# Shares on the output: where a mixture-of-experts stage multiplies by its routing shares, and how far its down products trail its up products

## The chip, the cores and the metric

The kernel runs on one Trainium2 chip, on eight cores, as one program with different inputs for each core. A core has TensorE (PE in the profile, with its weight loads as PEld), VectorE (DVE), ScalarE (ACT), GpSimd (POOL) and SyncE (SP), which here issues all transfers. The engines run their own instruction streams and meet only at semaphores. The metric is the device time of the slowest core, in microseconds (us), lower is better. Times are medians over runs; the profile is of one execution, on its slowest core.

## What is computed

Two transformer-like layers on an input of 2 x 2048 tokens with 128 features. The first six parts of the work (a linear attention with its feed-forward net, a soft mixture of 32 experts, and a causal attention with eight heads) are the same in both kernels. The change lies in the last: a mixture of eight gated experts, of which each token uses the two with the largest router scores.

```python
logits = xf @ router_w.T
scores = jax.nn.softmax(logits, axis=-1)
topk_scores, topk_ids = jax.lax.top_k(scores, TOP_K)            # TOP_K = 2
topk_scores = topk_scores / topk_scores.sum(-1, keepdims=True)
cw = (jax.nn.one_hot(topk_ids, N_EXPERTS, dtype=xf.dtype) * topk_scores[..., None]).sum(1)

def body(acc, inputs):
    wg, wu, wd, w = inputs
    h = jax.nn.silu(xf @ wg) * (xf @ wu)                        # 128 -> 512
    acc = acc + w[:, None] * (h @ wd)                           # 512 -> 128
    return (acc, None)
...
x = x + gb * _L1_ffn_ref(h, ...)                                # gb: one number per feature
```

`w` is the share of an expert in each token, zero for six of the eight. It may be multiplied on the hidden values `h` or on the output `h @ wd`: the result is the same.

## The kernel before

Each of the eight cores owns 512 tokens in this stage. Features lie on the 128 partitions and tokens along the free dimension, so every tile is 128 x 512. All eight experts are computed densely for all tokens. An expert's 512 hidden features are four pieces of 128; the kernel runs over 32 chunks `n`, with expert `m = n // 4` and piece `c = n % 4`.

Products are made in a single-pass 32-bit format of lower precision (`F32R`). To keep precision, each operand is split into a first half (rounded to that format) and a second half (what is left), and a product is three matmuls: first with first, second with first, first with second. `WPART[0]` and `WPART[1]` are the halves of the weights, `FTPART` those of the tokens, `HPART` those of the hidden values. For seven of the eight experts the weights are split during the attention before this stage, since the ring `WPART` has seven places (`RING`); the eighth reuses the first expert's place, so its split has to stand within this stage.

A chunk passes through these steps (the names are of before):

- `up(n)` on TensorE: three matmuls for the gate into bank `n % 3`, three for the up product into bank `3 + n % 3` (L1798).
- ScalarE: `SILU` of the gate (L878).
- VectorE: `HS`, the up bank times `SILU` (L1361), into a ring of six (`HIDDEN`).
- GpSimd: `HW`, which is `HS` times `CWB[m]`, the expert's shares spread over the partitions (L651), into a ring of four (`WEIGHTED`).
- ScalarE: `HPART[0]`, a copy of `HW` rounded to `F32R` (L886), into a ring of four (`HALVED`).
- VectorE: `HPART[1]`, what is left of `HW` (L1368).
- `down(n)` on TensorE: three matmuls (L1809), all 96 of them into the one bank 7, which sums over all experts.

At the end VectorE multiplies bank 7 by the gate `MODC[:, 2:3]` and adds `XOT`, the tokens themselves (L1375), and SyncE sends `FTO` out in one transfer (L533).

The shares come from the router's logits: VectorE finds the two best of eight (`best_experts`) and works out their shares (`best_shares`), TensorE turns them (`turn_shares`, L1824), VectorE splits them into `CWT` (L1349, L1351), and for each expert one TensorE product with a matrix of ones and zeros spreads the row over all partitions into bank 6 (`shares`, L1819), which ScalarE copies to `CWB[m]` (L881). In the profile `HS` and `SILU` lie in `PROB`, `HW` in `SCRATCH`, `CWB` in `VQ`, and banks are named by pairs (`pair0` is banks 0 and 1).

The order on each engine is written out by hand, each engine in its own loop over `n`. `following(n, lag)` says which older chunks an engine handles in its turn `n`: ScalarE's first half follows five turns behind, VectorE's second half six, TensorE's `down` seven, and each lag shrinks by one at three turns:

```python
HI_LAG = 5
LO_LAG = 6
DOWN_LAG = 7
CAUGHT_UP = (12, 18, 30)
```

The eighth expert's weights are split in turn 13: VectorE casts all three parts (L1281), GpSimd subtracts three times (L633), both in between their chunks.

Of the kernel before, what the change touches and what calls it, by code (L numbers as in the profile page):

```python
# [7 lines left out]
ALU = mybir.AluOpType  # L8
# [13 lines left out]
P = 128  # L22
# [72 lines left out]
HI_LAG = 5  # L95
LO_LAG = 6
DOWN_LAG = 7
CAUGHT_UP = (12, 18, 30)


def following(n, lag, later=0):

    done = lambda n: max(0, n + 1 - lag + sum(n >= step + later for step in CAUGHT_UP))
    return range(done(n - 1), done(n))
# [9 lines left out]
WEIGHTED = 4  # L114
# [28 lines left out]
def build(nc, d, out):  # L143
    with ExitStack() as ctx:
# [124 lines left out]
        HW = SCRATCH[:, :].rearrange("p (r n) -> p r n", r=WEIGHTED)  # L269
# [112 lines left out]
        s_ot = sem("s_ot")  # L382
# [53 lines left out]
        s_wt = sem("s_wt")  # L436
        s_hhi = sem("s_hhi")
# [56 lines left out]
        SHARES_AT = {2: (0,), 3: (1,), 4: (2,)} | {FC * (m - 1) + 1: (m,) for m in range(3, E1)}  # L494
# [8 lines left out]
        def _(sp):  # L503
# [28 lines left out]
            sp.wait_ge(s_done, 1)  # L532
            sp.dma_start(out["out"], FTO[:, :]).then_inc(s_out, 16)  # L533
            sp.wait_ge(s_out, 16)

        @block.gpsimd
        def _(pool):
# [107 lines left out]
            for n in range(E1 * FC):  # L645

                pool.wait_ge(s_hs, n + 1)
                pool.wait_ge(s_cwb, n // FC + 1)
                if n >= WEIGHTED:
                    pool.wait_ge(s_hlo, n - WEIGHTED + 1)  # L650
                pool.tensor_tensor(HW[:, n % WEIGHTED, :], HS[:, n % HIDDEN, :], CWB[:, n // FC, :], ALU.mult).then_inc(s_wt, 1)  # L651
                if n == 13:
                    for m in range(RING, E1):
                        rest_of_weights(m)

        @block.scalar
        def _(act):
# [215 lines left out]
            for n in range(E1 * FC + HI_LAG - len(CAUGHT_UP)):  # L873
                if n < E1 * FC:
                    if n >= 2:
                        act.wait_ge(s_hs, n - 1)
                    act.wait_ge(s_g, n + 1)
                    act.activation(SILU[:, n % 2, :], BANK[n % 3], ACT.Silu).then_inc(s_sg, 1)  # L878
                for m in SHARES_AT.get(n, ()):
                    act.wait_ge(s_cwp, m + 1)  # L880
                    act.activation(CWB[:, m, :], BANK[6], ACT.Copy).then_inc(s_cwb, 1)  # L881
                for k in following(n, HI_LAG):
                    act.wait_ge(s_wt, k + 1)
                    if k >= HALVED:
                        act.wait_ge(s_dn, k - HALVED + 1)
                    act.activation(HPART[0][:, k % HALVED, :], HW[:, k % WEIGHTED, :], ACT.Copy).then_inc(s_hhi, 1)  # L886

        @block.vector
        def _(dve):
# [385 lines left out]
            def first_part_of_weights(m):  # L1275
# [3 lines left out]
                if m >= RING:  # L1279
                    dve.wait_ge(s_dn, (m - RING + 1) * FC)  # L1280
# [30 lines left out]
            def best_experts():  # L1311
# [8 lines left out]
                dve.tensor_tensor(LEAD[:, :], BEST[:, :, 0], BEST[:, :, 1], ALU.subtract).then_inc(s_diff, 1)  # L1320
                for t in range(OWN):
                    i = dve.max_index(WHICH[:, t, :], BEST[:, t, :], RL[:, t, :])
# [22 lines left out]
            def shares_turned():  # L1345
# [3 lines left out]
                dve.tensor_copy(CWT[0:E1, :], BANK[6][0:E1, :]).then_inc(s_route, 1)  # L1349
                dve.wait_ge(s_route, 8)  # L1350
                dve.tensor_tensor(CWT[32:32 + E1, :], BANK[6][0:E1, :], CWT[0:E1, :], ALU.subtract).then_inc(s_cwl, 1)  # L1351

            best_experts()
            best_shares()
            for n in range(E1 * FC + LO_LAG - len(CAUGHT_UP)):
                if n < E1 * FC:
                    dve.wait_ge(s_u, n + 1)
                    dve.wait_ge(s_sg, n + 1)
                    if n >= HIDDEN:
                        dve.wait_ge(s_wt, n - HIDDEN + 1)  # L1360
                    dve.tensor_tensor(HS[:, n % HIDDEN, :], BANK[3 + n % 3], SILU[:, n % 2, :], ALU.mult).then_inc(s_hs, 1)  # L1361
                if n == 0:
                    shares_turned()
# [538 lines left out]
```

## Time and profile before

| what | value |
|---|---|
| time, median of 3 runs | 317.71 us (317.51 to 318.04) |
| the profiled execution's own time | 317.61 us |
| its span on core 6, the slowest (others 312.8 to 314.3 us) | 315.9 us |
| busy: TensorE, VectorE, ScalarE, GpSimd | 240.5, 205.1, 158.0, 135.0 us |
| the changed stage on core 6, first up to the last transfer's issue | 235.04 to 313.28 us |
| matmuls of the ups (L1798) | 192, 50.8 us |
| matmuls of the downs (L1809) | 96, 27.7 us |
| GpSimd's products with the shares (L651) | 32, mean 1438 ns |
| VectorE's second halves (L1368) | 32, mean 950 ns |

A row of the timeline gives the start, the duration, the engine, the line and the operation, output before input; in brackets stands how long the engine was idle before it and what ended that. Durations of successive instructions overlap a little: two in a row on VectorE start closer together than one of them lasts, and a matmul's row lasts longer than its turn in the pipeline.

### The profile page before, as it was taken

Reading aid. Unit: us, or ns where it says so; the run is one execution under the profiler, and the core shown is the slowest. Engines: PE = TensorE matmul, PEld = TensorE weight load, DVE = VectorE, ACT = ScalarE, POOL = GpSimd, SP = SyncE. Lnnn points to the kernel's source line nnn. Section 1 sums busy time; section 2 is a strip of 40 time slices with the busy share of each in tenths; the row PEclk is TensorE's granted clock in tenths of the full one; section 3 lists DMA queues with packets and bytes.
Section 4 is the critical chain, followed back from the end, with each engine's and each line's share of the span. In section 5 each row is a group of like instructions: output and inputs, shape, how many; then the busy total and the mean of one; then the engine's idle time right before and its main releaser. Section 6 shows DMA issues by size and latency. Waiting matters only on the chain.

```text
span 315.9 us, 4882 instructions; the slowest of 8 cores (312.8 to 315.9 us)
## 1 busy us (share of the span) xinstructions
PE 240.5 (76%) x1664; PEld 154.8 (49%) x1664; DVE 205.1 (65%) x626; ACT 158.0 (50%) x287; POOL 135.0 (43%) x136
## 2 busy tenths in 40 slices
PE   0457679999594179852866779788779999989994
PEld 0235555644232042841755633232456777767772
DVE  1899967566714730059974866888575568786675
ACT  3257247253233420403477788979433665546561
POOL 5358152642401023012312006767431668997571
PEclk9999979999789558995556758999958999999999
DMA  6999700005107960034000003344300000000000
GB/s 163 297 341 336 268 12 2 2 1 203 62 1 232 295 272 2 2 70 149 1 0 0 3 0 98 106 149 152 102 0 0 0 0 3 1 0 0 2 1 33
DMA packets 7976, 26.55 MB, mean 84 GB/s; under 512 B 976, under 2 KB 3216, under 8 KB 6928
## 3 DMA queue, kind: packets, MB, share of 16 engines
q1 hardware_dynamic: 7952, 26.25, 25.8%
q8 instruction: 13, 0.21, 0.3%
q14 instruction: 11, 0.09, 0.1%
HBM read 25.98 MB, written 0.26 MB: 83 GB/s over the span
## 4 chain that ended last, share of the span: by engine, by line
PE 48%; DVE 29%; ACT 10%; issue 6%; POOL 4%; DMA 2%; DVEq 0%; SPq 0%; ACTq 0%; POOLq 0%
PE pair L1798 12%; PE pair L1809 6%; DVE STATS L913 5%; PE pair L1502 4%; DVE PROB L1258 4%; ACT PROB L854 4%; PE pair L1511 3%; PE pair L1614 3%; PE pair L1733 3%; DVE MV L922 2%; PE pair L1632 2%; POOL RSTD L551 2%; ACT KQS L796 2%; DMA WMOD<-in_wmod 2%; DVE LATE L957 1%
## 5 line engine op out<-in xcount | busy, mean ns | idle before, releaser
L551 POOL TENSOR_TENSOR RSTD<-VAR,HALF 128x4 f32<-128x4 f32 x25 | 26.4, 1056 | 74.1 <-DVE VAR L927 74.1
L651 POOL TENSOR_TENSOR SCRATCH<-PROB,VQ 128x512 f32<-128x512 f32 x32 | 45.5, 1438 | 24.9 <-DVE HPART L1368 16.0
L1798 PE MATMUL pair<-FTPART,WPART 128*128 128x512 f32 x192 | 50.8, 404 | 0.4 <-DVE RL L1314 0.4
L633 POOL TENSOR_TENSOR WPART<-WG,WPART 128x512 fp32r<-128x512 f32 x24 | 31.5, 1338 | 31.3 <-DVE WPART L1281 31.3
L1798 PEld LDWEIGHTS pair<-FTPART,WPART 128*128 128x128 f32 x192 | 37.0, 195 | 9.0 <-issue 1.2
L1361 DVE TENSOR_TENSOR PROB<-pair,PROB 128x512 f32<-128x512 f32 x32 | 22.1, 691 | 20.6 <-PE pair L1798 14.2
L854 ACT ACTIVATE PROB<-pair 128x1024 f32<-128x1024 f32 x34 | 32.3, 1032 | 5.4 <-PE pair L1733 3.5
L878 ACT ACTIVATE PROB<-pair 128x512 f32<-128x512 f32 x32 | 19.1, 598 | 25.4 <-PE pair L1798 24.6
L1368 DVE TENSOR_TENSOR HPART<-SCRATCH,HPART 128x512 fp32r<-128x512 f32 x32 | 30.0, 950 | 0.1
L1809 PE MATMUL pair<-HPART,WPART 128*128 128x512 f32 x96 | 27.7, 403 | 2.2 <-DVE HPART L1368 2.1
L1258 DVE TENSOR_TENSOR PROB<-PROB,MASK 128x128 f32<-128x128 f32 (+1 forms) x34 | 21.3, 650 | 6.3 <-ACT PROB L854 6.2
L1733 PE MATMUL pair<-PROB,VQ 128*32 128x512 f32 (+15 forms) x256 | 19.7, 421 | 5.8 <-DVE PROB L1258 5.4
L886 ACT ACTIVATE HPART<-SCRATCH 128x512 fp32r<-128x512 f32 x32 | 19.9, 628 | 4.2 <-POOL SCRATCH L651 4.2
L1809 PEld LDWEIGHTS pair<-HPART,WPART 128*128 128x128 f32 x96 | 17.1, 188 | 9.0 <-DVE HPART L1368 4.7
L1502 PE MATMUL pair<-LATE,SECOND 128*128 128x512 f32 x32 | 17.2, 680 | 1.1 <-ACT LATE L736 1.1
L721 ACT ACTIVATE LATE<-pair,FIRST 128x512 f32<-128x512 f32 x16 | 11.0, 687 | 11.2 <-PE pair L1502 11.2
L1401 PE MATMUL pair<-IDENT,Z 128*128 128x128 f32 x32 | 5.8, 311 | 12.4 <-ACT Z L664 6.2
L1668 PE MATMUL pair<-WQKV,FT 128*128 128x128 f32 x32 | 11.2, 448 | 5.3 <-ACT FT L801 3.3
L664 ACT ACTIVATE ZA<-H,SHIFT,RSTD 128x128 f32<-128x128 f32 x16 | 6.6, 479 | 17.1 <-POOL SHIFT L559 17.1
L1733 PEld LDWEIGHTS pair<-PROB,VQ 128*32 128x32 f32 x256 | 6.6, 111 | 16.2 <-DVE PROB L1258 10.2
L1511 PE MATMUL pair<-LATE,SECOND 128*128 128x512 f32 x32 | 14.4, 593 | 0.0
L1718 PE MATMUL pair<-SCRATCH,KPAIR 64*128 64x512 bf16 (+15 forms) x128 | 13.1, 307 | 0.9 <-ACT PROB L854 0.9
(247 smaller groups left out, 454.4 us busy)
## 6 DMA issues: line engine op xcount, KB each, us to landing
W<-in_w SPq DMA_DIRECT2D x4, 2048.0 KB, 24.5
LATE<-in_w SPq DMA_DIRECT2D x4, 2048.0 KB, 12.3
WG<-in_wg SPq DMA_DIRECT2D x8, 256.0 KB, 2.9
WG<-in_wu SPq DMA_DIRECT2D x8, 256.0 KB, 3.4
WG<-in_wd SPq DMA_DIRECT2D x8, 256.0 KB, 4.0
X<-in_x SPq DMA_DIRECT2D x4, 256.0 KB, 8.0
WMOD<-in_wmod SPq DMA_DIRECT2D x2, 384.0 KB, 17.8
SECOND<-in_second SPq DMA_DIRECT2D x1, 656.0 KB, 11.8
```

The source lines that it names most:

```text
L551: rstd = pool.tensor_tensor(RSTD[:, g, :], VAR[:, g, :], HALF[:, :], ALU.pow)
L633: i = pool.tensor_tensor(WPART[1][:, m % RING, k, :], WG[:, m % 2, k, :], WPART[0][:, m % RING, k, :], ALU.subtract)
L651: pool.tensor_tensor(HW[:, n % WEIGHTED, :], HS[:, n % HIDDEN, :], CWB[:, n // FC, :], ALU.mult).then_inc(s_wt, 1)
L854: act.activation(PROB[:, u % 4], PAIRS[u % 3][:, :, :], ACT.Exp, scale=SIM_SCALE).then_inc(s_p, 1)
L1258: dve.tensor_tensor(first, first, mask, ALU.mult).then_inc(s_pm, 1)
L1361: dve.tensor_tensor(HS[:, n % HIDDEN, :], BANK[3 + n % 3], SILU[:, n % 2, :], ALU.mult).then_inc(s_hs, 1)
L1368: dve.tensor_tensor(HPART[1][:, k % HALVED, :], HW[:, k % WEIGHTED, :], HPART[0][:, k % HALVED, :], ALU.subtract).then_inc(s_hlo, 1)
L1502: pe.matmul(BANK[2 + c % 2], F1W[:, P * c:P * (c + 1)], XNT[:, GW * g:GW * (g + 1)], start=True, stop=True).then_inc(s_f1, 1)
L1511: i = pe.matmul(BANK[5], F2W[:, c, :], GH[:, g % 2, c, :], start=(c == 0), stop=(c == FC - 1))
L1733: i = pe.matmul(BANK[6 + q][32 * h:32 * (h + 1), GW - w:GW], VQ[:, kt, QH * q + h, :], PROB[:, u % 4, bank, at:at + w], start=(kt == 0), s ...
L1798: i = pe.matmul(BANK[3 * k + n % 3], WPART[w][:, m % RING, k, P * c:P * (c + 1)], FTPART[f][:, :], start=(step == 0), stop=(step == 2))
L1809: i = pe.matmul(BANK[7], WPART[w][:, m % RING, 2, P * c:P * (c + 1)], HPART[f][:, n % HALVED, :], start=(n == 0 and step == 0), stop=(n == ...
```

## The change

Five things change, all of them in the last stage.

1. GpSimd no longer multiplies the hidden values. VectorE multiplies each expert's output by the shares instead (`shared_out`, eight times in place of 32) and adds it to a sum in SBUF (`accumulated`), which begins with `XOT`. The gate `MODC[:, 2:3]` moves into ScalarE's copy of the shares. Outputs of even and odd experts use banks 7 and 6.
2. The lags become fixed: both halves are made one turn behind, the down two turns behind.
3. Banks are dealt anew: gates in 0 and 1, ups in 2 to 4, shares in 5, and `up(n)` waits for the `SILU` of chunk `n - 2` ahead of its gate and for the product of chunk `n - 3` ahead of its up half.
4. The eighth expert's first half is cast by ScalarE in three pieces (turns 13 to 15), and GpSimd's three subtractions are all that it has left in the stage.
5. The finding of the best experts' places, the shares' arithmetic and their turning move behind chunks 0, 1 and 2. The last expert's output is multiplied, added and sent in two halves of 256 tokens.

The core of the diff:

```diff
-HI_LAG = 5
-LO_LAG = 6
-DOWN_LAG = 7
-CAUGHT_UP = (12, 18, 30)
+CHUNKS = E1 * FC
+HALVES_LAG = 1
+DOWN_LAG = 2
+CAST_AT = range(13, 16)
...
+def weighted_at(n):
+    m, c = divmod(n - HALVES_LAG - DOWN_LAG, FC)
+    return m if c == FC - 1 and 0 <= m < E1 - 1 else None
...
-        SHARES_AT = {2: (0,), 3: (1,), 4: (2,)} | {FC * (m - 1) + 1: (m,) for m in range(3, E1)}
+        SHARES_AT = {4: 0} | {FC * m + 2: m for m in range(1, E1)}
...
GpSimd
-            for n in range(E1 * FC):
-                pool.wait_ge(s_hs, n + 1)
...
-                pool.tensor_tensor(HW[:, n % WEIGHTED, :], HS[:, n % HIDDEN, :], CWB[:, n // FC, :], ALU.mult).then_inc(s_wt, 1)
+            for m in range(RING, E1):
+                rest_of_weights(m)
...
ScalarE
+            for n in range(CHUNKS + HALVES_LAG):
+                k = n - HALVES_LAG
+                if k >= 0:
+                    act.wait_ge(s_hs, k + 1)
+                    if k >= HALVED:
+                        act.wait_ge(s_dn, k - HALVED + 1)
+                    act.activation(HPART[0][:, k % HALVED, :], HS[:, k % HIDDEN, :], ACT.Copy).then_inc(s_hhi, 1)
+                if n < CHUNKS:
...
+                    act.activation(SILU[:, n % 2, :], gate_bank(n), ACT.Silu).then_inc(s_sg, 1)
+                if n in SHARES_AT:
...
+                    act.activation(CWB[:, m, :], SHARE_BANK, ACT.Identity, scale=MODC[:, 2:3]).then_inc(s_cwb, 1)
+                if n in CAST_AT:
...
+                    i = act.activation(WPART[0][:, 0, k, :], WG[:, RING % 2, k, :], ACT.Copy)
...
VectorE
+            for n in range(CHUNKS + HALVES_LAG):
+                m = weighted_at(n)
+                if n >= HALVES_LAG:
+                    second_half(n - HALVES_LAG)
+                if m is not None:
+                    shared_out(m)
+                if n < CHUNKS:
+                    hidden(n)
+                if m is not None:
+                    accumulated(m)
...
+            for h in range(HALVES):
+                cols = slice(GW // 2 * h, GW // 2 * (h + 1))
+                dve.tensor_tensor(SHARED_OUT[:, cols], out_bank(E1 - 1)[:, cols], CWB[:, E1 - 1, cols], ALU.mult).then_inc(s_wt, 1)
+            for h in range(HALVES):
...
+                dve.tensor_tensor(FTO[:, cols], SHARED_OUT[:, cols], ACC[:, cols], ALU.add).then_inc(s_done, 1)
```

Three places show what this makes of the order. In all of them `HPART0<-` is a first half, `HPART1<-` a second half, `PROB<-pair..,PROB` the product of a chunk, `PROB<-pair..` alone its `SILU`.

VectorE in the steady loop, before (L1361 is the product of a chunk, L1368 the second half of one four to five chunks older):

```order
L1368 TENSOR_TENSOR HPART1<-SCRATCH,HPART0 128x512 [waits s_hhi]
L1361 TENSOR_TENSOR PROB<-pair2,PROB 128x512 [waits s_wt,s_sg,s_u]
L1368 TENSOR_TENSOR HPART1<-SCRATCH,HPART0 128x512 [waits s_hhi]
L1361 TENSOR_TENSOR PROB<-pair2,PROB 128x512 [waits s_wt,s_sg,s_u]
L1368 TENSOR_TENSOR HPART1<-SCRATCH,HPART0 128x512 [waits s_hhi]
```

and now, with the output's product (L1387) and the addition (L1394) of one expert:

```order
L1373 TENSOR_TENSOR HPART1<-PROB,HPART0 128x512 [waits s_dn,s_hhi]
L1379 TENSOR_TENSOR PROB<-pair1,PROB 128x512 [waits s_sg,s_u]
L1373 TENSOR_TENSOR HPART1<-PROB,HPART0 128x512 [waits s_dn,s_hhi]
L1387 TENSOR_TENSOR SCRATCH<-pair3,VQ 128x512 [waits s_acc,s_cwb,s_dn]
L1379 TENSOR_TENSOR PROB<-pair2,PROB 128x512 [waits s_sg,s_u]
L1394 TENSOR_TENSOR SCRATCH<-SCRATCH 128x512 [waits s_wt]
L1373 TENSOR_TENSOR HPART1<-PROB,HPART0 128x512 [waits s_dn,s_hhi]
L1379 TENSOR_TENSOR PROB<-pair1,PROB 128x512 [waits s_sg,s_u]
```

Product and second half still alternate; the second half now belongs to the chunk whose product stands right ahead of it and reads `PROB` itself, and once in four chunks a product of an output bank stands between second half and product.

TensorE behind the last up (L1798), before (L1809 down):

```order
L1809 MATMUL pair<-HPART,WPART 128x512 [waits s_hlo]
L1809 MATMUL pair<-HPART,WPART 128x512 x2
L1809 MATMUL pair<-HPART,WPART 128x512 [waits s_hlo]
L1809 MATMUL pair<-HPART,WPART 128x512 x2
L1809 MATMUL pair<-HPART,WPART 128x512 [waits s_hlo]
L1809 MATMUL pair<-HPART,WPART 128x512 x2
L1809 MATMUL pair<-HPART,WPART 128x512 [waits s_hlo]
L1809 MATMUL pair<-HPART,WPART 128x512 x2
L1809 MATMUL pair<-HPART,WPART 128x512 [waits s_hlo]
L1809 MATMUL pair<-HPART,WPART 128x512 x2
L1809 MATMUL pair<-HPART,WPART 128x512 [waits s_hlo]
L1809 MATMUL pair<-HPART,WPART 128x512 x2
```

and now, with the last up's two parts first (L1846 up, L1857 down):

```order
L1846 MATMUL pair<-FTPART,WPART 128x512 [waits s_sg,s_wlo]
L1846 MATMUL pair<-FTPART,WPART 128x512 x2
L1846 MATMUL pair<-FTPART,WPART 128x512 [waits s_hs]
L1846 MATMUL pair<-FTPART,WPART 128x512 x2
L1857 MATMUL pair<-HPART,WPART 128x512 [waits s_hlo]
L1857 MATMUL pair<-HPART,WPART 128x512 x2
L1857 MATMUL pair<-HPART,WPART 128x512 [waits s_hlo]
L1857 MATMUL pair<-HPART,WPART 128x512 x2
L1857 MATMUL pair<-HPART,WPART 128x512 [waits s_hlo]
L1857 MATMUL pair<-HPART,WPART 128x512 x2
```

Six downs stood behind the last up, and now three.

ScalarE around the copies of the weights, which did not stand there before (L885 first half, L890 `SILU`, L894 shares, L899 weights):

```order
L890 ACTIVATE PROB<-pair0 128x512 [waits s_g,s_hs]
L899 ACTIVATE WPART0<-WG 128x512 [waits s_dn,s_we1]
L885 ACTIVATE HPART0<-PROB 128x512 [waits s_dn,s_hs]
L890 ACTIVATE PROB<-pair0 128x512 [waits s_g,s_hs]
L894 ACTIVATE VQ<-pair2,MODC 128x512 [waits s_cwp]
L899 ACTIVATE WPART0<-WG 128x512 [waits s_dn,s_we1]
L885 ACTIVATE HPART0<-PROB 128x512 [waits s_dn,s_hs]
```

One copy of the weights stands behind each of three chunks' `SILU`, ahead of the next first half.

## Rows read from the trace of the kernel before

**Rows 1.** The page: span, and the granted clock of TensorE in forty slices.

```profile
span 315.9 us, 4882 instructions; the slowest of 8 cores (312.8 to 315.9 us)
...
PEclk9999979999789558995556758999958999999999
```

**Rows 2.** The chain in order of time (start us, us, what), four chunks' stretch.

```profile
291.80 0.68 PE pair L1809 x3
292.48 1.36 PE pair L1798 x6
293.83 0.43 PE pair L1819
294.26 0.88 PE pair L1809 x3
```

**Rows 3.** The timeline, one chunk of the same stretch, TensorE and VectorE.

```profile
301.10 1.52 PE L1798 MATMUL pair<-FTPART,WPART 128*128 128x512 f32 x6
...
302.73 0.69 DVE L1361 TENSOR_TENSOR PROB<-pair,PROB 128x512 f32<-128x512 f32 x1 [0.75 <-PE pair L1798]
```

**Rows 4.** The chain in order of time, where it leaves TensorE and returns.

```profile
269.62 1.30 POOL SCRATCH L651
...
282.69 0.97 PE pair L1809 x3
...
310.11 2.36 PE pair L1809 x9
```

**Rows 5.** The timeline, hands between VectorE and ScalarE, and two VectorE instructions in a row.

```profile
240.80 0.69 DVE L1361 TENSOR_TENSOR PROB<-pair,PROB 128x512 f32<-128x512 f32 x1 [0.57 <-PE pair L1798]
241.54 0.60 ACT L878 ACTIVATE PROB<-pair 128x512 f32<-128x512 f32 x1 [0.85 <-DVE PROB L1361]
...
242.24 0.69 DVE L1361 TENSOR_TENSOR PROB<-pair,PROB 128x512 f32<-128x512 f32 x1 [0.76 <-ACT PROB L878]
...
249.36 0.63 ACT L886 ACTIVATE HPART<-SCRATCH 128x512 fp32r<-128x512 f32 x1
249.55 0.69 DVE L1361 TENSOR_TENSOR PROB<-pair,PROB 128x512 f32<-128x512 f32 x1 [0.65 <-ACT PROB L878]
...
250.16 0.68 DVE L1368 TENSOR_TENSOR HPART<-SCRATCH,HPART 128x512 fp32r<-128x512 f32 x1
```

**Rows 6.** The timeline, GpSimd's splits of weights and VectorE's second halves beside them.

```profile
270.88 4.76 POOL L633 TENSOR_TENSOR WPART<-WG,WPART 128x512 fp32r<-128x512 f32 x3
...
272.56 0.68 DVE L1368 TENSOR_TENSOR HPART<-SCRATCH,HPART 128x512 fp32r<-128x512 f32 x1
...
274.63 1.57 DVE L1368 TENSOR_TENSOR HPART<-SCRATCH,HPART 128x512 fp32r<-128x512 f32 x1
```

**Rows 7.** The timeline of the start; busy us and granted clock (0.55) from 239 to 240.

```profile
235.04 2.90 PE L1798 MATMUL pair<-FTPART,WPART 128*128 128x512 f32 x6 [0.38 <-DVE RL L1314]
...
235.42 0.08 DVE L1322 MATCH_VALUE_LOAD WHICH<-BEST,RL 128x8 f32 x1
...
236.51 0.16 DVE L1335 TENSOR_SCALAR SHARE<-LEAD 128x4 f32<-128x4 f32 x1
...
237.11 0.19 DVE L1343 TENSOR_TENSOR CW<-HOT 128x32 f32<-128x32 f32 x1
...
237.98 0.69 DVE L1361 TENSOR_TENSOR PROB<-pair,PROB 128x512 f32<-128x512 f32 x1 [0.68 <-PE pair L1798]
...
238.83 0.68 DVE L1349 CAST CWT<-pair 8x512 fp32r<-8x512 f32 x1 [0.16 <-PE pair L1824]
...
239.00:240.00 1.00, 1.00 (x4) 0.79 (x3) 0.96 (x2) 0.00 (x0) 0.00 (x0) 0.55 0.00 0
```

**Rows 8.** The timeline of the end, and the transfers' row of the output (KB, us to landing).

```profile
312.50 0.75 DVE L1375 SCALAR_TENSOR_TENSOR FTO<-pair,MODC,X 128x512 f32<-128x512 f32 x1 [1.24 <-PE pair L1809]
313.28 0.35 SPq L533 DMA_DIRECT2D out<-FTO  x1
...
out<-FTO SPq DMA_DIRECT2D x1, 256.0 KB, 2.2
```

More of the change, by code:

```diff
@@ L436, in build @@
         s_wt = sem("s_wt")
+        s_acc = sem("s_acc")
         s_hhi = sem("s_hhi")
@@ L1348, in shares_turned @@
                 dve.wait_ge(s_zero, 5)
-                dve.tensor_copy(CWT[0:E1, :], BANK[6][0:E1, :]).then_inc(s_route, 1)
+                dve.tensor_copy(CWT[0:E1, :], SHARE_BANK[0:E1, :]).then_inc(s_route, 1)
                 dve.wait_ge(s_route, 8)
-                dve.tensor_tensor(CWT[32:32 + E1, :], BANK[6][0:E1, :], CWT[0:E1, :], ALU.subtract).then_inc(s_cwl, 1)
-            best_experts()
[L1354 to L1361, printed above, removed]
+                dve.tensor_tensor(CWT[32:32 + E1, :], SHARE_BANK[0:E1, :], CWT[0:E1, :], ALU.subtract).then_inc(s_cwl, 1)
@@ L1378, in _ @@
+            for h in range(HALVES):
+                cols = slice(GW // 2 * h, GW // 2 * (h + 1))
+                dve.wait_ge(s_wt, E1 + h)
+                dve.tensor_tensor(FTO[:, cols], SHARED_OUT[:, cols], ACC[:, cols], ALU.add).then_inc(s_done, 1)
         @block.tensor
@@ L1791, in up @@
                     pe.wait_ge(s_route, 1)
-                if n >= 3:
-                    pe.wait_ge(s_hs, n - 2)
-                for k, s_gu in enumerate((s_g, s_u)):
+                if n >= 2:
+                    pe.wait_ge(s_sg, n - 1)
+                for k, (s_gu, bank) in enumerate(((s_g, gate_bank(n)), (s_u, up_bank(n)))):
+                    if k and n >= 3:
+                        pe.wait_ge(s_hs, n - 2)
                     for step, (w, f) in enumerate(((0, 0), (1, 0), (0, 1))):
@@ L1818, in shares @@
                     pe.wait_ge(s_cwl, 1)
-                pe.matmul(BANK[6], SPREAD[:, m, :], CWT[:, :], start=True, stop=True).then_inc(s_cwp, 1)
+                pe.matmul(SHARE_BANK, SPREAD[:, m, :], CWT[:, :], start=True, stop=True).then_inc(s_cwp, 1)
             def turn_shares():
@@ L1823, in turn_shares @@
                 for t in range(OWN):
-                    i = pe.transpose(BANK[6][0:E1, P * t:P * (t + 1)], CW[:, t, :], IDENT[:, :])
+                    i = pe.transpose(SHARE_BANK[0:E1, P * t:P * (t + 1)], CW[:, t, :], IDENT[:, :])
                 i.then_inc(s_cwt, 1)
-            for n in range(E1 * FC + DOWN_LAG - len(CAUGHT_UP)):
-                if n < E1 * FC:
+            for n in range(CHUNKS + DOWN_LAG):
+                if n < CHUNKS:
                     up(n)
-                if n == 0:
+                if n == 2:
                     turn_shares()
-                for m in SHARES_AT.get(n, ()):
-                    shares(m)
-                for k in following(n, DOWN_LAG, 1):
-                    down(k)
+                if n in SHARES_AT:
+                    shares(SHARES_AT[n])
+                if n >= DOWN_LAG:
+                    down(n - DOWN_LAG)
 def first_of(i, place):
```

97 lines of the change are left out of this document (52 added, 45 removed).

## The prediction

> **What bounds the kernel now.** I read the page first, then the chain of waits in order of time, then the timeline of the expert stage. The span is 315.9 us and the change touches only what follows 235.0 us [rows 1, 7]. "Chunk" below is one of the 32 pieces (8 experts, 4 pieces each); "down" and "up" are TensorE's products of one chunk, 3 and 6 matmuls.
>
> The chain shows TensorE alone over long stretches: an up takes 1.36 us, a down 0.68 us, so a chunk costs 2.04 us; a share product put between costs 0.43 us and makes the next down 0.88 instead of 0.68, 0.63 us more [rows 2]. Four chunks and one share are 4 x 2.04 + 0.63 = 8.79 us. In such a stretch VectorE and ScalarE wait for TensorE: the up that starts at 301.10 ends its issue at 302.46 and VectorE starts 0.27 us later [rows 3].
>
> In two places the chain leaves TensorE. From 269.62 to 282.69 it runs through GpSimd, which multiplies each chunk by the share (1.30 us) and has to split the eighth expert's weights between chunks; at the end it runs through VectorE and GpSimd's last two chunks [rows 4]. What TensorE loses there is worked out below.
>
> **Part by part: TensorE.** Its matmuls stay the same in number. The downs come two chunks behind instead of four to seven. At the start the turning of the shares no longer stands ahead of the second up; it moves behind the third. Had TensorE no wait, core 6 would read: start 235.04; 12 matmuls at the low clock, 0.445 us each (six of them and 0.27 us of handover lie between 235.04 and 237.98 [rows 7]), 5.3 us; 30 ups x 1.36 = 40.8; 32 downs x 0.68 = 21.8; 8 shares x 0.63 = 5.0; turning of the shares with its wait about 0.9. Sum 73.8, so 308.9 us. The last down really ended at 312.47 (310.11 + 2.36 [rows 4]): 3.6 us of waits that the change could return.
>
> **GpSimd.** Its 32 multiplications go (1.30 us each [rows 4]). What remains is the split of the eighth expert's weights, 3 instructions of 4.76 us together [rows 6], started now by ScalarE's three copies at chunks 13 to 15 in place of one VectorE cast. TensorE wants that result only at chunk 28, some 20 us later: hidden there, but not on VectorE (below).
>
> **The new round trip.** With GpSimd gone, the two halves of a chunk are made at once, and the order on VectorE is: second half of chunk n-1, then the product of chunk n. The second half waits for ScalarE's first half, and that for VectorE's product of the same chunk. So VectorE cannot be faster than this loop: product 0.69 us, handover to ScalarE 0.05 (241.49 to 241.54), first half 0.63, handover back 0.10 (242.14 to 242.24), and the second half, behind which the next VectorE instruction starts 0.60 later (the pitch of two in a row is 0.61, from 249.55 to 250.16, of 0.69) [rows 5]. Sum 2.07 us a chunk, against TensorE's 2.04. Before, five to six chunks of distance hid this loop; now it is closed.
>
> **The new work on VectorE.** Once per expert comes a product of the bank of outputs with the share, of the form of 249.55: 0.61 us more in the loop, as it stands between second half and product. The addition to the sum stands behind the product, while VectorE waits 0.78 us for ScalarE anyway: it takes about 0.6, so nothing is lost. ScalarE's share copy (0.60) and its three weight copies use its slack of the loop; I take 0.3 us for all. So four chunks cost 4 x 2.07 + 0.61 = 8.89 us on VectorE, 0.10 us more than on TensorE: the bound passes to the loop of VectorE and ScalarE, by little. TensorE does not see it at once: a chunk's down starts 4.08 us after its up ended (two ups and two downs between), and the way to its second half is 0.27 + 0.69 + 0.05 + 0.63 + 0.10 + 0.68 + 0.05 = 2.47 us, a reserve of 1.6 us. VectorE may fall behind by that much; it shows only in the tail.
>
> **GpSimd beside VectorE.** The second halves read two operands from SBUF. Beside a GpSimd instruction one took 1.57 us instead of 0.68, 0.89 more; yet the one at 272.56, in the midst of the splits, took 0.68 [rows 6]. The three splits meet two or three second halves; I take 0.9 us in all. Both ends: nothing (they fall into VectorE's waits), and 2.6 us (two whole GpSimd instructions of 1.3 us). The Trainium skill (SBUF — State Buffer, "Who interferes with whom") states that a VectorE instruction with two SBUF inputs and a GpSimd one that reads SBUF exclude each other for their whole length, and that the first to start wins. By it the upper end would be the likely one if GpSimd always came first; the 1.57 us row agrees with it, and the 0.68 us row with the other order of the two.
>
> **Start.** VectorE's first product stays at 237.98. The finding of places (1.1 us, 235.42 to 236.5) moves behind it, and the shares' arithmetic (0.79 us, 236.51 to 237.30) behind the second product [rows 7]. The second up ends at about 240.35 (low clock until about 239.9), so product 1 starts at 240.6; its first half is back at 240.6 + 1.47 = 242.07, which hides the shares' arithmetic; product 2 at 242.67; the two instructions that turn the shares into CWT cost 0.61 each beyond it (0.68 us, [rows 7]) and second half 2 follows: product 3 starts at about 245.2.
>
> **The sum.** From product 3 to product 31 are 28 loops: 28 x 2.07 = 58.0; seven output products x 0.61 = 4.3; ScalarE 0.3; GpSimd 0.9. Product 31 starts at 245.2 + 63.5 = 308.7. Its second half ends 1.47 + 0.68 later, 310.8; the last down follows with no work in front of it, 0.04 + 0.97 (as the one at 282.69 [rows 4]) + 0.04: 311.9. Then come two products and two additions of 256 columns, which no row has; each costs at least half of the pitch of 512 columns, 0.30, and at most all of it, 0.61. I take 0.35, since the columns are most of a row's time: 4 x 0.35 = 1.4 (1.2 to 2.4). The last output transfer is issued at 313.3. Before, it was issued at 313.28 [rows 8]: the 3.6 us regained are spent on the loop and the last chunk (TensorE's 308.9 against 311.9, 3.0 us) and on the longer end (1.4 against 0.75). The second transfer carries half of the bytes; the whole one landed in 2.2 us [rows 8], so 0 to 0.2 us less. The span stays at 315.8, the run at 317.5, where the profiled execution took 317.61; the median of three was 317.71, 0.1 more. I forecast 317.5 us.
>
> **Rivals.** A: TensorE stays the bound. For it speaks that the two periods differ by 0.10 us in 8.8, and that a handover read 0.02 us too long is worth 0.6 us over 28 loops. Then the last up ends its issue 1.0 us before the last second half is ready beyond the two downs, so 308.9 + 1.0 + 0.25, + 1.4: last issue 311.6, 1.7 us earlier: 316.0 us. Against it speaks that every term of the loop is a row.
>
> B, slower: the loop is longer than its rows, since each hand now waits for two semaphores (the other half's and the ring of four). Place: the second half, 28 times. At 0.05 us each it costs 1.4 us, 318.9 us; it decides from 0.03 us on. Against it speaks that VectorE's product already waited for three and started within 0.10 us.
>
> C, slower: GpSimd's three splits hold VectorE's second halves for 2.6 us instead of 0.9, at chunks 15 to 18: 1.7 us more, 319.2 us; it decides from 1.6 us on. By the rule above it is the case in which GpSimd starts first each time.
>
> D, slower: TensorE is granted the low clock again (as in the start of this stage, where the mean of the microsecond from 239 is 0.55 [rows 7]) in one of its new gaps; there an up costs 2.67 instead of 1.36, some ten chunks of it 3 us beyond the reserve: 321 us. Against it speaks that the granted clock stayed at nine tenths or more in every slice of the page from 245 us on, the waits between 269 and 283 included [rows 1].
>
> **Numbers.** Forecast (within 0.2%, 0.64 us, about what a measurement of this kernel can tell from no change) 0.40; A 0.32; B 0.14; C 0.10; D 0.04. Faster 0.32, same 0.40, slower 0.28. The range takes in A with a little below it, B and C, and leaves out D: 315.8 to 319.3.
>
> **What would show it.** Right: in the loop stretch VectorE's idle time ends with ScalarE's first half, not with TensorE's up; second halves at 0.68 us but for those beside the splits; products 2.07 us apart, 0.61 more once per expert; TensorE without waits until the last downs, then gaps of about 1 us before each of the last two. Wrong: VectorE waiting for ups (A), a period above 2.1 (B), second halves of 1.5 us or more at chunks 15 to 18 with a sum above 2 us (C), or a granted clock below 1.00 after 241 us (D). What would upset all of it is a wait that I do not see, such as that of an up for its bank.

## The result, and the profile after

The changed kernel took 316.64 us (median of 22 runs, 314.91 to 318.0) beside 317.61 us for the kernel before (22 runs of the same series). The ratio is 0.9966, 95% interval 0.9952 to 0.998: faster by 0.34%, about 1.1 us. The forecast was 317.5 us with "within 0.2%" the likeliest single case. That case did not come; "faster" had been given 0.32. The time lies inside the range, which at 3.5 us is three times as wide as the change. The ratios of experiments 9 and 11 leave out the two executions of their series in the chip's slower state (325.71 and 336.18 us).

The profiled execution itself took 317.56 us, hardly less than the 317.61 of before. The slowest core of one execution also carries what the earlier parts of the kernel did to it, and the cores' spans differ by 6 us. So from here on I use a **stage measure**: from the start of the first up to the end of VectorE's last instruction, read from the trace of every core, mean of eight. Before: 78.00 us (77.28 to 79.04 by core). After: 77.02 us (76.97 to 77.25). The stage became 0.98 us shorter, and nearly equal on all cores.

How long the stage takes on a core also depends on when TensorE is granted the high clock behind its first up (3.0 to 6.2 us behind it, by core, in the kernel before). For kernels with the same order of work up to product 3 (VectorE's product of chunk 3) I therefore also give the part **from product 3 to the end**: 67.13 us in the changed kernel, on all eight cores within 0.04.

The page of after, span and granted clock, then three groups of instructions (busy us, mean ns | idle us before them and what ended most of it):

```profile
span 315.8 us, 4854 instructions; the slowest of 8 cores (309.8 to 315.8 us)
...
PEclk9999959999879557995555799999967999999998
...
L647 POOL TENSOR_TENSOR WPART<-WG,WPART 128x512 fp32r<-128x512 f32 x24 | 31.0, 1317 | 68.8 <-ACT WPART L899 38.1
...
L1373 DVE TENSOR_TENSOR HPART<-PROB,HPART 128x512 fp32r<-128x512 f32 x32 | 23.3, 729 | 16.2 <-ACT HPART L885 15.4
...
L1379 DVE TENSOR_TENSOR PROB<-pair,PROB 128x512 f32<-128x512 f32 x32 | 21.9, 685 | 3.4 <-PE pair L1846 2.5
```

GpSimd's products are gone, the second halves (L1373) fell from a mean of 950 ns to 729, and VectorE's idle time ends with ScalarE's first half (15.4 us in all): as forecast. That sign does not tell the two bounds apart, though: it holds also where the products keep TensorE's pace, as those of chunks 11 and 12, which start at 264.23 and 266.26 us. And the chain of waits in order of time (start us, us, what) shows who sets the pace, and it is not only that loop:

```profile
243.84 0.70 PE pair L1857 x3
244.53 1.37 PE pair L1846 x6
245.91 0.68 PE pair L1857 x3
246.59 1.36 PE pair L1846 x6
247.94 0.43 PE pair L1867
248.37 0.88 PE pair L1857 x3
...
276.97 0.69 PE pair L1857 x3
277.67 0.04 issue
...
278.68 0.69 DVE PROB L1379
...
302.41 0.69 DVE PROB L1379
303.10 0.02 issue
303.12 0.64 ACT HPART L885
303.77 0.03 issue
303.79 0.51 DVE HPART L1373
304.30 0.09 issue
304.40 0.69 DVE PROB L1379
...
311.11 0.98 PE pair L1857 x3
```

Up to 277.67 us TensorE is the chain, at 2.04 us a chunk and 0.63 per share, the pace of before [rows 2]. Then the chain passes to the circle VectorE, ScalarE, VectorE and stays there to the last down. What lies between is in the timeline:

```profile
268.94 0.69 DVE L1379 TENSOR_TENSOR PROB<-pair,PROB 128x512 f32<-128x512 f32 x1 [0.59 <-ACT PROB L890]
...
273.97 4.24 POOL L647 TENSOR_TENSOR WPART<-WG,WPART 128x512 fp32r<-128x512 f32 x3 [38.06 <-ACT WPART L899]
...
274.91 0.90 DVE L1373 TENSOR_TENSOR HPART<-PROB,HPART 128x512 fp32r<-128x512 f32 x1 [0.70 <-ACT HPART L885]
...
277.11 1.65 DVE L1373 TENSOR_TENSOR HPART<-PROB,HPART 128x512 fp32r<-128x512 f32 x1 [0.70 <-ACT HPART L885]
...
300.41 0.68 DVE L1379 TENSOR_TENSOR PROB<-pair,PROB 128x512 f32<-128x512 f32 x1
...
301.13 0.63 ACT L885 ACTIVATE HPART<-PROB 128x512 fp32r<-128x512 f32 x1 [0.88 <-DVE PROB L1379]
...
301.80 0.69 DVE L1373 TENSOR_TENSOR HPART<-PROB,HPART 128x512 fp32r<-128x512 f32 x1 [0.70 <-ACT HPART L885]
...
302.40 0.68 DVE L1379 TENSOR_TENSOR PROB<-pair,PROB 128x512 f32<-128x512 f32 x1
...
309.12 0.97 PE L1857 MATMUL pair<-HPART,WPART 128*128 128x512 f32 x3 [0.38 <-DVE HPART L1373]
...
311.11 0.96 PE L1857 MATMUL pair<-HPART,WPART 128*128 128x512 f32 x3 [1.02 <-DVE HPART L1373]
312.11 0.76 DVE L1418 TENSOR_TENSOR SCRATCH<-pair,VQ 128x256 f32<-128x256 f32 x2 [1.06 <-PE pair L1857]
312.79 0.75 DVE L1422 TENSOR_TENSOR FTO<-SCRATCH 128x256 f32<-128x256 f32 x2
313.23 0.82 SPq L547 DMA_DIRECT2D out<-FTO  x2
```

Beside GpSimd's subtractions two second halves take 0.90 and 1.65 us, 1.2 us more than two plain ones. VectorE falls behind and runs at its own pace, the products 1.99 us apart (300.41 to 302.40). Four chunks with the inserted output product take 8.57 us (products at 298.42 and 306.99), TensorE's four 8.79. VectorE therefore gains 0.22 us per expert on TensorE.

How late VectorE is can be read as the start of a product less the start of the last matmul of its up: 0.51 us where it waits for nothing else (chunk 12). Chunk 13's product, the first line above, comes 0.63 us later than that, ahead of any subtraction: the `SILU` starts after 0.26 us of idle time that nothing in the profile ends, and the product 0.46 us behind the `SILU`'s end instead of 0.10. This pause stands in experiments 1 and 2 as well, with the same 0.63 us on every core, so neither the weight copies nor the subtractions make it; what does, no run shows. At the product of 278.68 us (chunk 17) 0.4 us of it are left, and with the 1.2 us VectorE is 1.6 us late. Fourteen chunks at 0.22 us per four win back 0.8, and 0.8 us are left at the last downs, where TensorE waits 0.38 and 1.02 us (before, its waits from 243 to 313 us summed to 2.1).

### The profile page after: what moved, and what is told of

Its sections match the earlier page's. It is cut to its first block, busy times and chain, and to the rows that moved or that the text cites. A ratio compares the mean times of both kernels' runs of the same rounds, so it can differ in the third digit from the quotient of the medians.

```text
span 315.8 us, 4854 instructions; the slowest of 8 cores (309.8 to 315.8 us)
## 1 busy us (share of the span) xinstructions
PE 239.4 (76%) x1664; PEld 156.7 (50%) x1664; DVE 206.8 (65%) x642; ACT 160.5 (51%) x290; POOL 89.0 (28%) x104
## 4 chain that ended last, share of the span: by engine, by line
PE 39%; DVE 34%; ACT 10%; issue 5%; DMA 5%; POOL 4%; SPq 1%; DVEq 0%; ACTq 0%
PE pair L1846 8%; DVE STATS L928 5%; PE pair L1548 4%; PE pair L1857 4%; DMA WG<-in_wd 3%; DVE PROB L1379 3%; PE pair L1557 3%; PE pair L1660 3%; DVE MV L937 2%; POOL WPART L647 2%; PE pair L1678 2%; ACT HPART L885 2%; DVE PROB L1273 2%; DVE HPART L1373 2%; ACT KQS L802 2%
## 5 line engine op out<-in xcount | busy, mean ns | idle before, releaser
L1846 PE MATMUL pair<-FTPART,WPART 128*128 128x512 f32 x192 | 50.8, 404 | 0.4 <-DVE RL L1327 0.4
L1846 PEld LDWEIGHTS pair<-FTPART,WPART 128*128 128x128 f32 x192 | 37.6, 196 | 8.6 <-issue 0.4
L1373 DVE TENSOR_TENSOR HPART<-PROB,HPART 128x512 fp32r<-128x512 f32 x32 | 23.3, 729 | 16.2 <-ACT HPART L885 15.4
L885 ACT ACTIVATE HPART<-PROB 128x512 fp32r<-128x512 f32 x32 | 20.3, 634 | 26.7 <-DVE PROB L1379 26.7
L1857 PE MATMUL pair<-HPART,WPART 128*128 128x512 f32 x96 | 28.2, 402 | 1.4 <-DVE HPART L1373 1.4
L1273 DVE TENSOR_TENSOR PROB<-PROB,MASK 128x128 f32<-128x128 f32 (+1 forms) x34 | 22.8, 696 | 4.7 <-ACT PROB L860 4.6
L1779 PE MATMUL pair<-PROB,VQ 128*32 128x512 f32 (+15 forms) x256 | 18.4, 399 | 8.2 <-DVE PROB L1273 8.1
L1857 PEld LDWEIGHTS pair<-HPART,WPART 128*128 128x128 f32 x96 | 17.1, 188 | 7.2 <-DVE HPART L1373 2.7
L890 ACT ACTIVATE PROB<-pair 128x512 f32<-128x512 f32 x32 | 18.8, 587 | 1.8 <-PE pair L1846 1.4
L1044 DVE TENSOR_TENSOR X<-X,pair 128x512 f32<-128x512 f32 x4 | 2.7, 684 | 16.0 <-PE pair L1563 16.0
L1764 PE MATMUL pair<-SCRATCH,KPAIR 64*128 64x512 bf16 (+15 forms) x128 | 11.5, 280 | 1.9 <-ACT PROB L860 1.5
```

Source lines behind the costliest of these rows:

```text
L885: act.activation(HPART[0][:, k % HALVED, :], HS[:, k % HIDDEN, :], ACT.Copy).then_inc(s_hhi, 1)
L1273: dve.tensor_tensor(first, first, mask, ALU.mult).then_inc(s_pm, 1)
L1373: dve.tensor_tensor(HPART[1][:, k % HALVED, :], HS[:, k % HIDDEN, :], HPART[0][:, k % HALVED, :], ALU.subtract).then_inc(s_hlo, 1)
L1779: i = pe.matmul(BANK[6 + q][32 * h:32 * (h + 1), GW - w:GW], VQ[:, kt, QH * q + h, :], PROB[:, u % 4, bank, at:at + w], start=(kt == 0), s ...
L1846: i = pe.matmul(bank, WPART[w][:, m % RING, k, P * c:P * (c + 1)], FTPART[f][:, :], start=(step == 0), stop=(step == 2))
L1857: i = pe.matmul(out_bank(m), WPART[w][:, m % RING, 2, P * c:P * (c + 1)], HPART[f][:, n % HALVED, :], start=(c + step == 0), stop=(c == FC ...
```

## The experiments

Edits are against the changed kernel unless "before" is said. All figures are the stage measure; the forecasts on record are numbers for it too.

**1. No split of the eighth expert's weights.** It bounds all that the split costs.

```diff
 ScalarE
-                if n in CAST_AT:
+                if False:
 GpSimd
-            for m in range(RING, E1):
-                rest_of_weights(m)
```

> The kernel after, without the split of the eighth expert's weights in the stage: ScalarE's three copies and GpSimd's three subtractions are left out, so the eighth expert is computed with the first one's weights. Measure: the stage, from the start of the first up to the end of VectorE's last instruction, mean of eight cores (before 78.0 us, after 77.0). Theory T (TensorE sets the pace, 8.79 us per four chunks; the loop of VectorE and ScalarE, 8.57, only falls behind beside the splits and wins back 0.22 us per expert, and the tail shows the 0.8 us not yet won back): 76.2 us, VectorE's products stay tied to the ups to the end, the gap before the last down but one is gone. Rival L (the loop sets the pace all along): 76.7 to 77.0, second halves still late at the end.

**2. Only GpSimd's part of it left out.** ScalarE's three copies stay.

> As the run without the split, but ScalarE's three copies stay and only GpSimd's subtractions are left out (the eighth expert's second weight halves are the first one's). Theory P (GpSimd beside VectorE's second halves makes the lag, 0.2 + 1.0 us in the trace): about 76.2 us, as without both. Rival S (ScalarE's copies between SILU and first half make it): 76.8 to 77.0, as after.

Measured: 76.22 us in experiment 1 and 76.28 us in experiment 2, both as forecast by the first theory. The split costs 0.80 us, all of it GpSimd's three subtractions beside VectorE. From product 3 to the end the two take 66.32 and 66.33 us: the copies cost nothing that can be read. The tail of experiment 1 shows that even now the last chunk's loop ends the stage:

```profile
307.71 0.69 DVE L1377 TENSOR_TENSOR PROB<-pair,PROB 128x512 f32<-128x512 f32 x1
...
309.85 0.97 PE L1855 MATMUL pair<-HPART,WPART 128*128 128x512 f32 x3 [0.90 <-DVE HPART L1371]
```

**3. The addition right behind the output's product**, which lengthens VectorE's loop once per expert.

```diff
                 if m is not None:
                     shared_out(m)
+                    accumulated(m)
                 if n < CHUNKS:
                     hidden(n)
-                if m is not None:
-                    accumulated(m)
```

> The addition of an expert's output stands ahead of the chunk's product on VectorE, 0.6 us more in the loop once per expert. Theory T (loop 8.57, TensorE 8.79): the loop becomes 9.18 us per four chunks and the bound; it falls 0.39 us behind per expert over seven experts and the 1.2 us of the splits are not won back: 77.0 - 0.8 + 2.7 + 1.2 = 80.1 us. Rival L (loop 8.89 as I forecast, so 9.50): 77.0 + 7 x 0.61 = 81.3 us. If neither bounds: 77.0.

Measured: 81.73 us (81.36 to 82.05), above both forecasts. Timeline and a window of core 3 (length; busy us of TensorE, its loads, VectorE, ScalarE, GpSimd; granted clock, DMA), then the last down of core 1:

```profile
309.83 0.68 DVE L1387 TENSOR_TENSOR SCRATCH<-pair,VQ 128x512 f32<-128x512 f32 x1
...
310.55 0.69 DVE L1394 TENSOR_TENSOR SCRATCH<-SCRATCH 128x512 f32<-128x512 f32 x1
...
311.16 0.68 DVE L1379 TENSOR_TENSOR PROB<-pair,PROB 128x512 f32<-128x512 f32 x1
...
313.29 0.97 PE L1856 MATMUL pair<-HPART,WPART 128*128 128x512 f32 x3 [1.49 <-DVE HPART L1373]
...
315.28 1.65 PE L1856 MATMUL pair<-HPART,WPART 128*128 128x512 f32 x3 [1.02 <-DVE HPART L1373]
...
315.00:317.00 2.00, 1.65 (x3) 0.83 (x3) 0.26 (x2) 0.00 (x0) 0.00 (x0) 0.50 0.00 0
```

```profile
312.44 0.96 PE L1856 MATMUL pair<-HPART,WPART 128*128 128x512 f32 x3 [1.02 <-DVE HPART L1373]
```

The addition needs its own product's result and starts 0.72 us behind it, not 0.61. Four chunks take 9.3 us (products at 292.54 and 301.86), 0.51 more than TensorE's 8.79: the circle now does pace the stage, seven times 0.51 is 3.6 us. The 0.8 us that the changed kernel wins back between chunk 17 and the end are not won back here. On cores whose product 3 starts at the same time, product 31 indeed comes 4.4 us later (76.81 beside 72.43 us behind the first up). The rest is the clock: on cores 0 and 3 the last three matmuls run at a granted clock of 0.50, 1.65 us instead of 0.96, on cores 5 and 6 at 0.53 and 0.72, on the other four at 1.00; 0.3 us on the mean. 77.02 + 4.4 + 0.3 = 81.7. The low clock follows waits of 1.49 and 1.02 us on core 3, but core 1 has the same two waits and keeps the high clock, so the waits alone do not decide it. The first theory missed the low clock, the 0.12 us in the circle, and 0.4 us of lag (1.6, not 1.2). The run shows that a loop beyond TensorE's pace costs its full excess, and that the changed kernel's loop is below it.

**4. The split six chunks earlier** (`CAST_AT = range(7, 10)`), which leaves VectorE more chunks to win back what it lost.

> ScalarE's three weight copies at chunks 7 to 9 in place of 13 to 15, GpSimd's subtractions follow. Nothing is left out. Theory T: the lag of 1.2 us has one and a half experts more to be won back at 0.22 us each; at the end 0.8 - 0.33 = 0.45 us are left, 76.7 us. Rival L (the loop sets the pace, nothing is won back): 77.0.

Measured: 76.50 us, 0.52 less, where 0.33 was forecast. A loop slower than TensorE could not win back anything, so the direction is that of a loop faster than TensorE. The size has another make-up than the forecast's six chunks. In the changed kernel VectorE is late from chunk 13 on anyway, here from chunk 10 on: three chunks more of winning back, some 0.15 us. The other 0.4 us comes from the pause at chunk 13, which makes a product that is already late only 0.26 us later instead of 0.63.

**5. Routing ahead of chunk 0** instead of behind the first chunks.

```diff
             best_experts()
+            best_places()
+            best_shares()
...
-                if n == 0:
-                    best_places()
-                elif n == 1:
-                    best_shares()
-                elif n == 2:
+                if n == 2:
                     shares_turned()
```

> The kernel after, with the finding of the places and the shares' arithmetic put back ahead of the first product, as before; the turning stays behind the third up. Theory T (TensorE sets the pace at the start; it waited about 0.25 us for the shares behind the third up, while VectorE stood idle 2.5 us ahead of its first product): stage 77.02 - 0.25 = 76.8 us. Rival: the 1.9 us of small instructions delay the first halves, 77.0 or more.

Measured: 76.39 us (76.05 to 76.87), 0.4 less than forecast. The forecast took core 4's small wait for the shares. Other cores wait longer, and by their clock: core 5 of the changed kernel, timeline of TensorE:

```profile
233.72 2.45 PE L1846 MATMUL pair<-FTPART,WPART 128*128 128x512 f32 x10
237.21 0.60 PE L1872 MATMUL pair<-IDENT,CW 128*8 128x128 f32 x4 [1.04 <-DVE CW L1359]
```

There the high clock came 2.8 us behind the first up (5.5 us on core 3, which waits less than 0.1 us for the shares), and the time it saved went into waiting for the shares' arithmetic. That is why all eight cores of the changed kernel lie within 0.3 us: a core with an early clock gains nothing, and core 3, with the latest, is the longest. With the routing first the spread is 0.8 us and the mean 0.6 lower.

**6. Experiment 4 with the downs three chunks behind** (`DOWN_LAG = 3`).

> The early split (76.5 us) with the downs three chunks behind in place of two. Every up comes 0.68 us sooner, and one down more stands behind the last up. Theory T: the end is that of the loop, which starts late at product 3 (its start work) and wins back 0.22 us per expert; of the 0.68 us about 0.3 arrive, 76.2 us. Rival A: TensorE alone counts, 75.8. Rival L: the loop's chain alone counts, 76.5.

Measured: 75.91 us, 0.59 below experiment 4: between the first theory (76.2) and rival A (75.8), nearer to A. The gain does not lie at the end: from product 31 to VectorE's end both kernels take 4.55 us. It stands already at product 16, which starts 39.05 us behind the first up instead of 39.64. The ups come one down earlier, so that VectorE, which in experiment 4 waits for the ups of chunks 5 to 9, runs at its own pace from product 3 on. TensorE's wait at the end, which is one as in experiment 4 (1.02 us there), got shorter since one more down stands behind the last up; core 0:

```profile
310.69 0.96 PE L1857 MATMUL pair<-HPART,WPART 128*128 128x512 f32 x3 [0.60 <-DVE HPART L1373]
```

**7. The kernel before without the split in turn 13.** Is it GpSimd's product on every chunk that the change saves, or what the split does there?

> The kernel before, with the split of the eighth expert's weights left out (VectorE's cast and GpSimd's three subtractions; the eighth expert is computed with the first one's weights). Theory T: of before's 3.6 us of waits the 1.5 us between 269 and 283 us are the split's, which stops GpSimd's products for 4.8 us; the tail through GpSimd stays: 76.5 us. Rival G: GpSimd's products themselves make the waits, 77.5 to 78.0 us.

Measured: 75.75 us (75.34 to 76.62), below every forecast; 2.25 us less than before. Of these, 0.2 us are the start, where product 3 came 8.74 us behind the first up instead of 8.96. From product 3 to the end it is 67.01 us against 69.04: the split cost the kernel before 2.0 us, and costs the changed one 0.8. Without it the kernel **before** is by the stage measure 0.47 us shorter than the changed one (75.75 against 76.22), of which again some 0.2 us are its early clock. So 32 GpSimd products on the way cost nothing, since TensorE paces both; its waits stand at the end alone, 1.1 us here and 0.9 us in experiment 1. The change's 0.98 us are about 1.2 saved on the split less about 0.2 lost on the rest, and the new place of the routing alone (experiment 5) loses 0.6.

**8. One piece at the end** instead of two halves: one product, one addition, one transfer.

> The kernel after, with the last expert's output multiplied, added and sent in one piece, as before. The product's 0.61, a wait on its own result (0.1) and 0.68 us of addition are 1.4 us, as long as the four half pieces (312.11 to 313.54): stage 77.0 us. From VectorE's end to the span's end it is 2.65 us before and 2.25 us after; with one transfer I expect 2.65 again, so 0.4 us more in all. Rival: the half pieces cost time, stage 76.6.

Measured: 77.08 us, as the stage with halves (77.02). From VectorE's last end to the end of the span it takes 2.46 us (mean of the eight cores, 2.44 to 2.48), in the changed kernel 2.30 (2.28 to 2.32), and in the two profiles of before 2.51 and 2.47. The halves cost the stage nothing and bring the end forward by 0.16 to 0.2 us, not by the 0.4 that was forecast from core 6 alone. With the stage's 0.98 us the whole gain comes to 1.1 to 1.2, beside 1.1 measured.

**9. The kernel before with its split spread out**: VectorE casts one part each in turns 12, 14 and 16, GpSimd subtracts one each in turns 18, 21 and 24.

```diff
-                if n == 13:
-                    for m in range(RING, E1):
-                        rest_of_weights(m)
+                if n in (18, 21, 24):
+                    k = (n - 18) // 3
+                    pool.wait_ge(s_whi, E1)
+                    i = pool.tensor_tensor(WPART[1][:, 0, k, :], WG[:, RING % 2, k, :], WPART[0][:, 0, k, :], ALU.subtract)
```

> The kernel before, with the split of the eighth expert's weights spread out and nothing left out: VectorE casts one part each in turns 12, 14 and 16, GpSimd subtracts one part each in turns 18, 21 and 24 in place of three in a row in turn 13. Theory T (before lost its time only because three subtractions in a row stop GpSimd's products; GpSimd has 2.04 - 1.30 = 0.74 us to spare per chunk, so 1.3 us every three chunks are hidden): stage 76.0 us, as good as or better than after (77.0), without any of the change. Rival G (the product with the shares on GpSimd is what costs): 77.5 us or more.

Measured: 77.23 us (76.68 to 77.56), a miss on either side. In time the kernel took 317.63 us where the kernel before took 318.66 in the same series, ratio 0.9973 (0.9952 to 0.9994). From product 3 to the end it is 68.28 us: spreading returns 0.8 of the 2.0 us. GpSimd's timeline there:

```profile
274.88 1.30 POOL L651 TENSOR_TENSOR SCRATCH<-PROB,VQ 128x512 f32<-128x512 f32 x1 [0.72 <-DVE HPART L1371]
277.34 3.29 POOL L651 TENSOR_TENSOR SCRATCH<-PROB,VQ 128x512 f32<-128x512 f32 x2 [1.15 <-DVE HPART L1371]
280.60 1.29 POOL L655 TENSOR_TENSOR WPART<-WG,WPART 128x512 fp32r<-128x512 f32 x1
281.86 4.70 POOL L651 TENSOR_TENSOR SCRATCH<-PROB,VQ 128x512 f32<-128x512 f32 x3
```

Where it stands alone a product takes 1.30 us with 0.72 us of rest behind it; around the subtraction two took 3.29 us and three 4.70, with no rest. A subtraction of 1.29 us is not absorbed within a few chunks. How the remaining 1.3 us divide between GpSimd's queue and VectorE's second halves wasn't separated.

**10. Subtractions started in VectorE's gaps.** Each waits for the end of a second half, so that it runs while VectorE waits for ScalarE or multiplies out of a bank.

```diff
-            def rest_of_weights(m):
+            def rest_of_weights(m, after=(0, 0, 0)):
                 pool.wait_ge(s_whi, m + 1)
                 for k in range(3):
+                    if after[k]:
+                        pool.wait_ge(s_hlo, after[k])
...
+                rest_of_weights(m, (16, 17, 19))
```

> The kernel after, with each of GpSimd's three subtractions started right behind a second half of VectorE (chunks 15, 16 and 18), nothing left out. Between two second halves lie 1.3 us in which VectorE reads one operand from SBUF at most. Theory P (what costs is the overlap of a second half with a subtraction): the longest second half is 0.9 us in place of 1.65, the lag 0.4 in place of 1.2 us, stage 76.4 us. Rival: 77.0, second halves as long as before.

Measured: 76.25 us, 0.15 better than forecast. That is the 76.28 of experiment 2, with the work in place (66.33 us from product 3 to the end in both). The second halves' row of the tile `HPART` (minimum/median/maximum ns), the changed kernel, then this one:

```profile
L1373 DVE TENSOR_TENSOR HPART<-PROB,HPART x32: 686/693/1649, 241.1 to 310.4; 128x512 fp32r<-128x512 f32 x32
```

```profile
L1375 DVE TENSOR_TENSOR HPART<-PROB,HPART x32: 686/693/695, 240.9 to 309.5; 128x512 fp32r<-128x512 f32 x32
```

A subtraction still reaches 0.13 us into the next second half (0.14 at most on any core), which doesn't become longer by it:

```profile
275.73 1.29 POOL L649 TENSOR_TENSOR WPART<-WG,WPART 128x512 fp32r<-128x512 f32 x1 [40.06 <-DVE HPART L1375]
...
276.89 0.69 DVE L1375 TENSOR_TENSOR HPART<-PROB,HPART 128x512 fp32r<-128x512 f32 x1 [0.70 <-ACT HPART L887]
```

**11. All together**: 4, 5 and 6, and the subtractions in gaps (11, 12, 13).

> Together, on the kernel after: copies of the weights at chunks 7 to 9, subtractions behind the second halves of chunks 10 to 12, routing arithmetic ahead of the first product, downs three chunks behind. Theory T: the 75.9 us of the early split with three chunks, less 0.25 us for the turning and 0.2 us of the gap in front of the last down (0.6 there, 0.36 is left by the hands): 75.4 us. Against before 78.0 that is 2.6 us and with the halved last transfer 3.0 us of 317.6: 0.991 of before's time.

Measured: 75.35 us (74.48 to 75.97), as forecast. In time 316.65 us beside 318.66 for the kernel before in the same series, ratio 0.9917 (0.9886 to 0.9948). It is faster than before, and by the stage measure 1.67 us shorter than the changed kernel; those two were not timed against each other. One wait of TensorE at the end is left, on core 3:

```profile
310.36 0.96 PE L1857 MATMUL pair<-HPART,WPART 128*128 128x512 f32 x3 [0.34 <-DVE HPART L1375]
```

**12. The kernel before once more**, for how well the stage measure repeats.

> The kernel before, unchanged, profiled once more: how far the measure of the stage (mean of eight cores) repeats. If it repeats within 0.2 us of 78.0, the 2.2 us between before and before without the split, and the 0.8 us to the spread split, are the edits'; if it moves by 0.5 us or more, only differences above that may be read for the forms of before.

Measured: 78.07 us (first: 78.00). One repeat moved by 0.07 us, and the start alone by up to 0.2 us between kernels with the same start (experiment 7), so only stage differences above 0.2 us are read as the edit's. From product 3 to the end the two profiles give 69.04 and 69.01 us, so there differences of 0.1 us can be read.

## Why the prediction was off, step by step

- **The loop's size: the step that failed.** I took 2.07 us a chunk, of which 0.10 for the hand from the first half back to VectorE. That hand is 0.03 to 0.04 us (301.13 + 0.63 to 301.80). The 0.10 came from 242.14 to 242.24 [rows 5], which is the hand from the `SILU` to the product, another pair. The product to ScalarE was right (0.05 forecast, 0.04 measured), and so was the step behind the second half (0.60). Measured 1.99 a chunk and 8.57 per expert against a forecast of 8.89. The prediction had put the turning point itself, 0.02 us a hand, under rival A, and held against A that every term was a row. One of them was the row of another hand.
- **The bound.** "The bound passes to the loop" fell: at 8.57 against 8.79 TensorE paces, and the loop only shows once something has thrown VectorE back. Experiments 3 and 4 show both sides of it.
- **GpSimd beside VectorE.** 0.9 us forecast plus 0.3 for ScalarE; measured 1.2 and 0 at the place, 0.8 at the end (experiment 1). What the sum did not have at all is the pause at chunk 13, 0.63 us. The mechanism of rival C is real, at less than the 1.6 us from which it would have decided. The Trainium skill (SBUF — State Buffer, "Who interferes with whom") says that the two instructions shut each other out for their whole length; the 1.65 us row, 0.96 longer than a plain one, agrees with it, and so does experiment 10, where the subtractions overlap the second halves by 0.14 us at most and cost nothing.
- **Product 3 to 31.** Forecast 63.5 us, measured 62.58 (246.40 to 308.98): most of the gain. Start to product 3: 10.16 forecast, 9.89 measured (236.51 to 246.40). The sign "TensorE without waits until the last downs" missed here: it waits for the shares, 1.04 us on core 5. That the new place of the routing costs 0.6 us on the mean was not in the sum.
- **The tail.** Product 31 to the first output half 3.2 forecast, 3.13 measured (308.98 to 312.11); the halves 1.4 forecast, 1.43 measured (four instructions of 256 columns, 312.11 to 313.54). The sum of the stage: 78.3 forecast for core 6, 77.03 measured on core 4.
- **The last two gaps.** About 1 us each forecast; 0.38 and 1.02 measured. The first grows with VectorE's lag: it is gone in experiment 1, where no lag is left, and 1.49 us in experiment 3. VectorE lagged less here than forecast.
- **Rivals.** A came nearest, with a faster loop but a lag of 0.8 us that A did not have (316.0 against 316.64). B is out: the semaphores add nothing. D did not occur in the changed kernel (granted clock 1.00 from 300 to 313 us, both gaps included), but did at the end of experiment 3 on four of eight cores. D's price was wrong as a sum: ten ups at 2.67 instead of 1.36 us are 13 us more, not 3 beyond a reserve of 1.6.
- **Why the change gains at all** was read too simply. TensorE's 3.6 us of waits were put down to the structure of GpSimd's products; experiment 7 shows that 2.0 us of the stage was the split alone.
- **The number.** That the total came within 0.3% of the forecast is in part luck: the loop was forecast too slow (8.89 against 8.57), while the pause at chunk 13 and the waits for the shares, which both lengthen the stage, were missing.

## What to carry to other kernels

A loop through two engines that comes within a few per cent of the pacing engine must be summed with each hand read at its own pair of engines and operands: here 0.07 us in one hand decided the bound. Before an engine is taken off the path, run the kernel without the one irregular piece of work in its queue: the product looked costly, while the piece between the products was. Where GpSimd has to work beside a VectorE loop, let it start on the semaphore behind VectorE's two-operand instruction.

## What the runs showed of the hardware

- Hands through semaphores differ by pair: first half on ScalarE to second half on VectorE 0.03 to 0.04 us, `SILU` to a product that reads a bank 0.10 (250.03 + 0.60 to 250.73), product to ScalarE 0.04.
- A VectorE instruction that reads the result of the one ahead of it starts 0.72 us behind its start; one that doesn't, 0.59 to 0.61, for rows of 0.68.
- A second half of 0.69 us took up to 1.65 us beside a GpSimd subtraction, and at most 0.695 with the subtraction started right behind it (an overlap of 0.14 us at most with the next one).
- After waits of 1.49 and 1.02 us TensorE's last three matmuls were granted 0.50 of the clock, 1.2 GHz, and took 1.65 us on core 3 of experiment 3; on core 1 of the same execution, after the same two waits, they were granted 1.00 and took 0.96, as after 0.38 and 1.02 us in the changed kernel.
- 256 KB sent in two halves ended 2.30 us behind VectorE, in one piece 2.46 to 2.51 us (means of eight cores).
